# One Gram matmul per sample, and one copy of 128 partitions per PSUM bank, in a recommendation tower

## The chip, the cores and the metric

The kernel runs on one core of one Trainium2 chip. The metric is the device time of one execution in microseconds (us). The engines named below are TensorE (PE for its matmuls, PEld for the loads of its stationary operand, written LDWEIGHTS), VectorE (DVE), ScalarE (ACT), GpSimd (POOL) and SyncE (SP). They run their own instruction streams and meet at semaphores.

## The reference

A batch of 2048 samples is looked up in 26 embedding tables of 128 columns. Each sample then has 27 vectors: its dense features and its 26 rows. All 351 pairwise dot products of them, with the dense features ahead and once more behind, go through a perceptron of widths 607, 512, 256 and 1. Cut to what matters:

```python
e = jnp.stack([tbl_0[ids[:, 0]], ..., tbl_25[ids[:, 25]]], axis=1)             # 2048 x 26 x 128
combined = jnp.concatenate([dense_features[:, None, :], e], axis=1)            # 2048 x 27 x 128
interactions = jnp.einsum('bnd,bmd->bnm', combined, combined)
z = jnp.concatenate([dense_features, interactions[:, _TRIU_I, _TRIU_J]], axis=1)
h = jnp.concatenate([z, r_dense_features], axis=1)
h = jnp.maximum(h @ W_top1 + b_top1, 0.0)
h = jnp.maximum(h @ W_top2 + b_top2, 0.0)
y = h @ W_top3
```

## The kernel before

The batch is worked in 8 groups of 256 samples, each of 2 tiles of 128 (GROUPS, TILES). Groups 0 and 1 and the last two are written out, the four between run in a loop of two turns of two groups (over_groups, line 278).

Seven tables of 1000 rows are looked up by TensorE: DVE compares the ids with row numbers (line 621) and TensorE multiplies the resulting one-hot columns with the table, held in two parts (line 391). The other 19 tables are gathered by indirect DMAs that POOL issues one table and one tile at a time (line 364), 304 in all, into a ring of four tiles of rows. Before it refills a place of the ring POOL waits until TensorE has transposed the tile that was there (line 358). TensorE transposes the 19 gathered blocks of a tile in five batches q (turn_rows, line 405), ACT copies each batch out of PSUM into `features` (line 533). `features` holds for each of the 256 samples 32 columns of 128 partitions: 5 of padding, the dense vector, 26 rows.

The Gram step (products_of, lines 409 to 429) takes four samples at a time. Their 4 x 32 = 128 columns are the stationary operand, and 4 x 26 = 104 of the same columns are the moving one. Only the four 32 x 26 blocks on the diagonal of the 128 x 104 result are wanted. Four such matmuls (w) fill one PSUM bank, eight banks (r) make a tile, and the banks come from a ring of four (gram_ring: two named gram_ps, two named mlp_ps). copy_products (line 235) takes the wanted blocks out: four copies of 32 partitions for each bank, one for each sample j of the quads, since the blocks stand at different columns on each 32 partitions. By GRAM_SIDE, DVE copies bank r = 1 and 5 of a tile and ACT the other six (line 247 is inside copy_products for both). A bank is used again when its copy is done (gram_copied).

From `products` DVE turns pieces of 32 x 32 (turn_products, line 644: 26 instructions a tile), TensorE transposes those into rows of pairs (line 441), and the layers follow (lines 450, 452, 458, 463). The MLP of a group runs between the lookups of the next one. The order on TensorE is written out by hand in AFTER_UNIT and for_tiles. In a middle group it is: the lookups of units 0 to 6 with the MLP steps of the group before and the first tile's transposes in between, layer3 last (line 463, a stationary operand of one column); then bank r = 0 of the first tile, a batch of transposes of the second tile, bank 1, a batch, and so on through five batches; then banks 5 to 7; then the eight banks of the second tile. In the last group ("late" in for_tiles) the first tile's eight banks come first, then all five batches, then the second tile's eight banks; the last group's own MLP stands at the end (lines 489 to 520), where ACT's copies of the last banks and DVE's 26 pieces come ahead of it.

An fp32 matmul of the source stands in the trace as two pairs of LDWEIGHTS and MATMUL, called passes here.

Of the kernel before, what the change touches and what calls it, by code (L numbers as in the profile page):

```python
# [30 lines left out]
NODES = TABLES + 1  # L31
# [5 lines left out]
QUAD = 4  # L37
SLOT = P // QUAD
PAD = SLOT - NODES
# [60 lines left out]
def build(nc, dense_cols, ids_rows, ids_cols, tables, w1, w2, vectors, y):  # L100
# [5 lines left out]
    with ExitStack() as ctx:  # L106
        def sb(name, shape, dt=F32):
            return ctx.enter_context(nc.sbuf_tensor(name, shape, dt))
# [4 lines left out]
        def sem(name):  # L113
            return ctx.enter_context(nc.semaphore(name))
# [20 lines left out]
        features = sb("features", [P, GROUP, SLOT])  # L135
# [5 lines left out]
        products, by_sample, by_pair = (work[:, sum(widths[:i]):sum(widths[:i + 1])] for i in range(3))  # L141
# [4 lines left out]
        products = products.rearrange("p (n g) -> p n g", g=GROUP // QUAD)  # L146
# [14 lines left out]
        gram_ring = gram_ps + mlp_ps  # L161
# [38 lines left out]
        gram_copied = [sem("gram_copied_act"), sem("gram_copied_dve")]  # L200
# [25 lines left out]
        def gram_copies(side, r):  # L226

            return sum(GRAM_SIDE[n % 4] == side for n in range(r))
# [6 lines left out]
        def copy_products(engine, copy, side, group, s, r, first):  # L235

            if GRAM_SIDE[r % 4] != side:
                return
            engine.wait_ge(gram_done, (group * 2 + s) * QBANKS + (r + 1))
            if first and s == 0 and gram_copies(side, r) == 0:  # L240
                engine.wait_ge(lo_ready, NO)
            g = s * (TILE // QUAD) + 4 * r
            for j in range(QUAD):

                part = slice(j * SLOT, (j + 1) * SLOT)
                src = gram_ring[r % 4][part, 0:4 * QUAD * (NODES - 1)].rearrange("p (w i m) -> p i m w", w=4, i=QUAD)[:, j, :, :]
                ev = copy(products[part, :, g:g + 4], src)  # L247
            ev.then_inc(gram_copied[side], 1)

        def for_tiles(late, turn, multiply, between=lambda: None):  # L250

# [122 lines left out]
        def _(pe):  # L374
# [34 lines left out]
            def products_of(group, s, r, first):  # L409

                tile = group * 2 + s
                if r == 0:
                    pe.wait_ge(rows_copied, tile * TGROUPS + TGROUPS)
                    if s == 0:
                        pe.wait_ge(lookup_copied, group * NO + NO)
                        pe.wait_ge(dense_copied, group + 1)
                if not (first and s == 0 and r < 4):

                    side = GRAM_SIDE[r % 4]
                    pe.wait_ge(gram_copied[side], tile * gram_copies(side, QBANKS)  # L420
                               + (gram_copies(side, r + 1) - gram_copies(side, 4)))
                if s == 0 and r == 3 and not first:
                    pe.wait_ge(y_copied, group)
                for w in range(4):
                    c = s * TILE + (4 * r + w) * QUAD
                    mm = nc.tensor.matmul(gram_ring[r % 4][:, w * QUAD * (NODES - 1):(w + 1) * QUAD * (NODES - 1)],  # L426
                                          features[:, c:c + QUAD, :], features[:, c:c + QUAD, PAD:SLOT - 1],
                                          start=True, stop=True)
                mm.then_inc(gram_done, 1)

            def step(turn, odd, kind, n, first):
# [64 lines left out]
            for c in range(ZSLICES):  # L496
                pe.wait_ge(products_turned, (TILES - 1) * (NODES - 1) + TURNED_BY[c])
                for b in range(BLOCKS):
                    mm = nc.tensor.transpose(last_pairs[c][0:ZROWS[c], b * P:(b + 1) * P],
                                             by_sample[:, b, ZAT[c]:ZAT[c] + ZROWS[c]], ident[:])  # L500
                mm.then_inc(step_done["pairs"], 1)
            for c in range(ZSLICES):
                pe.wait_ge(pairs_copied, group * ZSLICES + (c + 1))
                for m in range(H1 // P):
                    mm = nc.tensor.matmul(last_layer1[m][:, 0:GROUP], w1z[0:ZROWS[c], c, m * P:(m + 1) * P],  # L505
                                          by_pair[0:ZROWS[c], c, :], start=False, stop=(c == ZSLICES - 1))
                    if c == ZSLICES - 1:
                        mm.then_inc(step_done["layer1"], 1)
            for c in range(H1 // P):
                pe.wait_ge(h1_ready, group * (H1 // P) + (c + 1))  # L510
                for m in range(H2 // P):
                    mm = nc.tensor.matmul(last_layer2[m][:, 0:GROUP], w2s[:, c, m * P:(m + 1) * P], h1[:, c, :],  # L512
                                          start=(c == 0), stop=(c == H1 // P - 1))
                    if c == H1 // P - 1:
                        mm.then_inc(step_done["layer2"], 1)
            for c in range(H2 // P):
                pe.wait_ge(h2_ready, group * (H2 // P) + (c + 1))
                mm = nc.tensor.matmul(last_layer3[0:1, 0:GROUP], w3s[:, c:c + 1], h2[:, c, :],
                                      start=(c == 0), stop=(c == H2 // P - 1))
# [3 lines left out]
        def _(act):  # L523
# [37 lines left out]
            def body(turn, odd, first, last):  # L561
                group = turn * 2 + odd
                for u in range(NO):
                    if u == 0 and early(turn, odd):
                        act.wait_ge(gram_done, group * (2 * QBANKS))
                    act.wait_ge(one_hot_used, group * NGRAN + used_by[u])
                    nc.scalar.copy(features[:, :, PAD + 1 + NG + u], lookup_columns(odd, u))\  # L567
                      .then_inc(lookup_copied, 1)
                    if first and u + SPLIT_AHEAD < NO:
                        upper_part(u + SPLIT_AHEAD)  # L570
                    for kind, n in after_unit(u, turn, odd):
                        if kind == "rows":
                            copy_rows(group, 0, n)
                        else:
                            step(group - 1, kind, n, (at_start(turn) and odd == 1), None)
                    if u == NO - 2:
                        act.wait_ge(dense_t_landed[odd], turn * 16 + 16)
                        nc.scalar.copy(features[:, :, PAD].rearrange("p (b g j) -> p b j g", b=BLOCKS, j=QUAD),
                                       dense_t[:, odd, :].rearrange("p (b j g) -> p b j g", j=QUAD, g=BLOCK)
                                       ).then_inc(dense_copied, 1)  # L580
                for_tiles(at_start(turn) or last, lambda s, q: copy_rows(group, s, q),
                          lambda s, r: copy_products(act, nc.scalar.copy, 0, group, s, r, first))
# [145 lines left out]
```

## Time and profile before

| what | value |
|---|---|
| time, median of 3 executions | 431.6 us (431.16 to 433.89) |
| span of the profiled execution | 431.5 us |
| busy PE / PEld / DVE / ACT / POOL | 372.4 / 344.1 / 243.9 / 209.2 / 297.7 us |
| mean granted TensorE clock | 0.972 of 2.4 GHz |

The span goes from the first to the last instruction of the profiled execution; the page gives no other time of it. A busy time is a union of records, so overlapped matmuls count once, and the ends of matmuls are modelled. A mean duration of a matmul or of a load is longer than the spacing at which they follow one another, since they overlap: what a stream of them costs is read from starts.

### The profile page before, as it was taken

Reading aid. Unit: us, or ns where it says so; the run is one execution under the profiler, and the core shown is the slowest. Engines: PE = TensorE matmul, PEld = TensorE weight load, DVE = VectorE, ACT = ScalarE, POOL = GpSimd, SP = SyncE. Lnnn points to the kernel's source line nnn. Section 1 sums busy time; section 2 is a strip of 40 time slices with the busy share of each in tenths; the row PEclk is TensorE's granted clock in tenths of the full one; section 3 lists DMA queues with packets and bytes.
Section 4 is the critical chain, followed back from the end, with each engine's and each line's share of the span. In section 5 each row is a group of like instructions: output and inputs, shape, how many; then the busy total and the mean of one; then the engine's idle time right before and its main releaser. Section 6 shows DMA issues by size and latency. Waiting matters only on the chain.

```text
span 431.5 us, 8423 instructions
## 1 busy us (share of the span) xinstructions
PE 372.4 (86%) x2688; PEld 344.1 (80%) x2688; DVE 243.9 (57%) x1011; ACT 209.2 (48%) x609; POOL 297.7 (69%) x344
## 2 busy tenths in 40 slices
PE   0775987997958999998989999998989988999887
PEld 0765987876857998897978988897989888898765
DVE  4996568008592049930979059911996069911360
ACT  2442626345632377443843377434843466435732
POOL 4777777777777777777777777777777777774000
PEclk9996998999897999999999999999999999999989
DMA  7995242122233223232323323322223212121000
GB/s 204 257 261 163 72 100 54 51 66 69 71 70 84 65 55 90 68 88 61 81 67 87 78 55 85 76 84 56 78 65 98 67 50 55 51 56 37 2 0 0
DMA packets 20842, 34.27 MB, mean 79 GB/s; under 512 B 6261, under 2 KB 14333, under 8 KB 20807
## 3 DMA queue, kind: packets, MB, share of 16 engines
q0 software_dynamic: 9728, 19.94, 18.3%
q1 hardware_dynamic: 10882, 13.68, 11.9%
q10 hardware_dynamic: 196, 0.24, 0.3%
q8 instruction: 16, 0.26, 0.3%
q14 instruction: 20, 0.16, 0.1%
HBM read 33.82 MB, written 0.01 MB: 78 GB/s over the span
## 4 chain that ended last, share of the span: by engine, by line
POOL 64%; issue 20%; PE 11%; DMA 2%; ACT 1%; DVE 1%; POOLq 0%
POOL rows L364 62%; PE gram_ps L426 2%; PE lookup_ps L391 2%; DMA index<-in_ids_cols 1%; PE mlp_ps L426 1%; PE mlp_ps L452 1%; POOL carrier L362 1%; ACT work L247 1%; DVE work L644 1%; PE rows_ps L405 1%; PE mlp_ps L458 1%; PE lookup_ps L505 1%; PE mlp_ps L505 1%; POOL index_now L359 1%; PE rows_ps L512 1%
## 5 line engine op out<-in xcount | busy, mean ns | idle before, releaser
L364 POOL DMA_INDIRECT rows<-in_tbl,index_now x304 | 289.2, 951 | 90.1 <-issue 87.9
L621 DVE TENSOR_SCALAR one_hot<-ids_all,row_number 125x256 fp32r<-125x256 int32 x448 | 139.0, 385 | 12.1 <-DMA ids_all<-in_ids_rows 6.6
L391 PE MATMUL lookup_ps<-one_hot,part_hi 125*128 125x256 f32 x448 | 118.7, 302 | 18.0 <-DVE part_lo L601 10.5
L391 PE MATMUL lookup_ps<-one_hot,part_lo 125*128 125x256 f32 x448 | 112.9, 290 | 0.0
L391 PEld LDWEIGHTS lookup_ps<-one_hot,part_hi 125*128 125x128 f32 x448 | 89.4, 200 | 19.2 <-issue 15.9
L391 PEld LDWEIGHTS lookup_ps<-one_hot,part_lo 125*128 125x128 f32 x448 | 89.3, 199 | 0.5
L426 PE MATMUL gram_ps<-features 128*128 128x104 f32 x512 | 65.8, 276 | 8.5 <-DVE work L247 5.4
L247 ACT COPY work<-mlp_ps 32x104 f32<-32x104 f32 x256 | 60.4, 236 | 25.7 <-PE mlp_ps L426 22.2
L426 PEld LDWEIGHTS gram_ps<-features 128*128 128x128 f32 x512 | 60.8, 192 | 13.8 <-DVE work L247 6.2
L405 PE MATMUL rows_ps<-ident,rows 128*128 128x128 f32 x304 | 48.3, 293 | 26.2 <-DMA rows<-in_tbl,index_now 24.4
L652 DVE COPY y_row<-mlp_ps 1x256 f32<-1x256 f32 x7 | 4.3, 608 | 109.3 <-PE mlp_ps L463 109.3
L567 ACT COPY features<-lookup_ps 128x256 f32<-128x256 f32 x56 | 33.7, 612 | 65.8 <-PE lookup_ps L391 65.8
L533 ACT COPY features<-rows_ps 128x512 f32<-128x512 f32 (+1 forms) x80 | 47.0, 603 | 37.1 <-PE rows_ps L405 36.2
L426 PE MATMUL mlp_ps<-features 128*128 128x104 f32 x512 | 63.0, 274 | 0.0
L405 PEld LDWEIGHTS rows_ps<-ident,rows 128*128 128x128 f32 x304 | 37.0, 151 | 31.7 <-issue 13.6
L644 DVE STREAM_TRANSPOSE work<-work 128x32 f32<-128x32 f32 x416 | 57.3, 196 | 7.6 <-issue 2.1
L426 PEld LDWEIGHTS mlp_ps<-features 128*128 128x128 f32 x512 | 60.1, 192 | 0.0
L247 DVE COPY work<-gram_ps 32x104 f32<-32x104 f32 x128 | 33.5, 262 | 43.3 <-PE gram_ps L426 41.6
L452 PE MATMUL mlp_ps<-work,w1z 120*128 120x256 f32 (+1 forms) x168 | 41.0, 378 | 0.0
L247 ACT COPY work<-gram_ps 32x104 f32<-32x104 f32 x128 | 30.2, 236 | 16.4 <-PE gram_ps L426 14.9
L452 PEld LDWEIGHTS mlp_ps<-work,w1z 120*128 120x128 f32 (+1 forms) x168 | 31.8, 189 | 4.6
L557 ACT ACTIVATE work<-mlp_ps,columns 128x256 f32<-128x256 f32 x30 | 14.2, 474 | 32.9 <-PE mlp_ps L452 32.9
(50 smaller groups left out, 171.9 us busy)
## 6 DMA issues: line engine op xcount, KB each, us to landing
ids_all<-in_ids_rows SPq DMA_DIRECT2D x49, 128.0 KB, 3.1
rows<-in_tbl,index_now POOLq DMA_INDIRECT x304
rows<-in_tbl SPq DMA_DIRECT2D x4, 448.0 KB
work<-in_tbl SPq DMA_DIRECT2D x3, 448.0 KB
dense_t<-in_dense_cols SPq DMA_DIRECT2D x8, 128.0 KB, 2.3
ids_all<-in_ids_rows SPq DMA_DIRECT2D x1, 768.0 KB, 8.9
w2s<-in_w SPq DMA_DIRECT2D x1, 512.0 KB
w1z<-in_w SPq DMA_DIRECT2D x2, 240.0 KB
```

Source lines behind the costliest of these rows:

```text
L247: ev = copy(products[part, :, g:g + 4], src)
L364: nc.gpsimd.indirect_dma_start(rows[:, slot, i, :], None, tables[f], bass.IndirectOffsetOnAxis(ap=index_now[:, slot, i:i + 1], axis=0),).t ...
L391: mm = nc.tensor.matmul(out, table[:, c, :], one_hot[:, g % ONE_HOT_SLOTS, c - part[0], :], start=(c == 0 and table is part_hi[u]), stop=( ...
L405: mm = nc.tensor.transpose(rows_ps[(s * TGROUPS + q) % 2][:, (n % 4) * P:(n % 4 + 1) * P], rows[:, slot, n, :], ident[:])
L426: mm = nc.tensor.matmul(gram_ring[r % 4][:, w * QUAD * (NODES - 1):(w + 1) * QUAD * (NODES - 1)], features[:, c:c + QUAD, :], features[:, ...
L452: mm = nc.tensor.matmul(out, w1z[0:ZROWS[c], c, n * P:(n + 1) * P], by_pair[0:ZROWS[c], c, :], start=False, stop=(c == ZSLICES - 1))
L505: mm = nc.tensor.matmul(last_layer1[m][:, 0:GROUP], w1z[0:ZROWS[c], c, m * P:(m + 1) * P], by_pair[0:ZROWS[c], c, :], start=False, stop=(c ...
L533: nc.scalar.copy(features[:, s * TILE:(s + 1) * TILE, PAD + 1 + n0:PAD + 1 + n1], rows_ps[(s * TGROUPS + q) % 2][:, 0:(n1 - n0) * P].rearr ...
L557: nc.scalar.activation(h1[:, n, :], src, ACT.Relu, bias=b1s[:, n:n + 1]).then_inc(h1_ready, 1)
L567: nc.scalar.copy(features[:, :, PAD + 1 + NG + u], lookup_columns(odd, u))\
L621: ins = nc.vector.tensor_scalar(one_hot[:, g % ONE_HOT_SLOTS, c - part[0], :], ids_all[0:ROWS, u, :], row_number[0:ROWS, kind, c:c + 1], N ...
L644: nc.vector.transpose(by_sample[:, s, at:at + SLOT], products[:, n, s * BLOCK:(s + 1) * BLOCK]).then_inc(products_turned, 1)
```

## The change

The Gram product of each sample becomes a matmul of its own. Sample j of a quad has its 32 columns as the stationary operand, 26 of them as the moving one, and writes partitions 32 j to 32 j + 31 of the bank, at columns 26 w to 26 w + 25. A bank holds the same 16 samples as before, in 104 columns in place of 416, and with the wanted blocks of all four j at the same columns, so that one copy of 128 partitions takes them out. Nothing else is touched: banks, ring, sides, semaphores and their counts stay.

```diff
-            for j in range(QUAD):
-
-                part = slice(j * SLOT, (j + 1) * SLOT)
-                src = gram_ring[r % 4][part, 0:4 * QUAD * (NODES - 1)].rearrange("p (w i m) -> p i m w", w=4, i=QUAD)[:, j, :, :]
-                ev = copy(products[part, :, g:g + 4], src)
-            ev.then_inc(gram_copied[side], 1)
+            src = gram_ring[r % 4][:, 0:4 * (NODES - 1)].rearrange("p (w m) -> p m w", w=4)
+            copy(products[:, :, g:g + 4], src).then_inc(gram_copied[side], 1)
...
                 for w in range(4):
                     c = s * TILE + (4 * r + w) * QUAD
-                    mm = nc.tensor.matmul(gram_ring[r % 4][:, w * QUAD * (NODES - 1):(w + 1) * QUAD * (NODES - 1)],
-                                          features[:, c:c + QUAD, :], features[:, c:c + QUAD, PAD:SLOT - 1],
-                                          start=True, stop=True)
+                    for j in range(QUAD):
+
+                        mm = nc.tensor.matmul(gram_ring[r % 4][j * SLOT:(j + 1) * SLOT, w * (NODES - 1):(w + 1) * (NODES - 1)],
+                                              features[:, c + j, :], features[:, c + j, PAD:SLOT - 1],
+                                              start=True, stop=True)
                 mm.then_inc(gram_done, 1)
```

## Rows read from the trace of the kernel before

**Rows 1.** The page, the chain that ended last: shares of the span by engine.
```profile
POOL 64%; issue 20%; PE 11%; DMA 2%; ACT 1%; DVE 1%; POOLq 0%
```
**Rows 2.** The same chain in order of time (start us, us, what), where POOL hands over.
```profile
368.23 0.94 POOL rows L364
369.48 2.51 DMA rows<-in_tbl,index_now
372.91 1.89 PE lookup_ps L391 x16
```
**Rows 3.** Busy time by stretch: a middle group, then the last one up to its second Gram step.
```profile
core 0: us, PE busy (x) PEld busy (x) DVE busy (x) ACT busy (x) POOL busy (x), PEclk, DMA share, GB/s
322.80:371.00 48.20, 44.43 (x336) 41.69 (x336) 29.18 (x126) 24.98 (x76) 36.82 (x42) 1.00 0.26 67
371.00:405.00 34.00, 31.36 (x221) 28.33 (x220) 10.62 (x36) 17.63 (x49) 18.00 (x19) 1.00 0.15 39
```
**Rows 4.** Waits from 322.8 to 371: us in total, times, longest us.
```profile
PE rows_ps L405 <- DMA rows<-in_tbl,index_now: 2.6, 2, 1.6
...
PE gram_ps L426 <- DVE work L247: 1.2, 1, 1.2
```
**Rows 5.** Groups by line and form: count, busy us, mean ns, idle before.
```profile
L426 PEld LDWEIGHTS gram_ps<-features 128*128 128x128 f32 x512 | 60.8, 192 | 13.8 <-DVE work L247 6.2 <-ACT features L533 5.2 <-issue 2.3
L247 ACT COPY work<-mlp_ps 32x104 f32<-32x104 f32 x256 | 60.4, 236 | 25.7 <-PE mlp_ps L426 22.2
L247 DVE COPY work<-gram_ps 32x104 f32<-32x104 f32 x128 | 33.5, 262 | 43.3 <-PE gram_ps L426 41.6
L463 PE MATMUL mlp_ps<-work,columns 128*1 128x256 f32 x28 | 7.2, 378 | 0.0
L463 PEld LDWEIGHTS mlp_ps<-work,columns 128*1 128x1 f32 x28 | 1.8, 82 | 3.0 <-issue 1.2
```
**Rows 6.** Timeline of the last group (start us, us, engine, line, instruction).
```profile
393.40 1.86 PEld L426 LDWEIGHTS gram_ps<-features 128*128 128x128 f32 x16 [0.44 <-ACT features L533]
393.58 0.94 POOL L364 DMA_INDIRECT rows<-in_tbl,index_now  x1 [0.30 <-issue]
399.93 1.98 ACT L247 COPY work<-mlp_ps 32x104 f32<-32x104 f32 x8 [0.59 <-PE mlp_ps L426]
400.52 0.91 PEld L405 LDWEIGHTS rows_ps<-ident,rows 128*128 128x128 f32 x8
400.63 1.04 PE L405 MATMUL rows_ps<-ident,rows 128*128 128x128 f32 x8
401.94 1.09 ACT L533 COPY features<-rows_ps 128x512 f32<-128x512 f32 x2
...
405.14 1.86 PEld L426 LDWEIGHTS gram_ps<-features 128*128 128x128 f32 x16 [0.91 <-ACT features L533]
411.68 1.98 ACT L247 COPY work<-mlp_ps 32x104 f32<-32x104 f32 x8 [0.59 <-PE mlp_ps L426]
412.28 0.73 PEld L495 LDWEIGHTS lookup_ps<-dense_t,w1d 128*128 128x128 f32 x4
413.69 3.67 DVE L644 STREAM_TRANSPOSE work<-work 128x32 f32<-128x32 f32 x26 [0.57 <-ACT work L247]
```
**Rows 7.** Timeline around a matmul with a stationary operand of one column (line 463).
```profile
199.12 0.27 PE L405 MATMUL rows_ps<-ident,rows 128*128 128x128 f32 x1
199.32 0.09 PEld L463 LDWEIGHTS mlp_ps<-work,columns 128*1 128x1 f32 x2 [0.17 <-issue]
199.32 1.02 PE L463 MATMUL mlp_ps<-work,columns 128*1 128x256 f32 x4
```
**Rows 8.** Busy time by stretch around a fall of the granted clock; columns as in Rows 3.
```profile
414.40:417.80 3.40, 1.73 (x10) 0.89 (x9) 2.85 (x21) 0.74 (x2) 0.00 (x0) 1.00 0.00 0
417.80:421.20 3.40, 3.40 (x10) 2.69 (x9) 0.00 (x0) 0.37 (x1) 0.00 (x0) 0.50 0.00 0
```

## The prediction, as put on record before the changed kernel ran

> **What bounds the kernel now.** I read the chain that ended last first. Most of it is POOL [rows 1]: it issues gather after gather, 0.94 us each with 0.30 of issue between [rows 6], and the chain leaves it only when tile 14's rows land at 372.0, 2.8 us after their last gather ended at 369.2 [rows 2]. From there on the chain is TensorE's, and the kernel ends 59.5 us later. So there are two regimes. Before 372 TensorE only has to keep up with POOL; after 372 what TensorE takes, the kernel takes.
>
> Second view, busy time by stretch. In a middle group TensorE is busy for 44.4 of 48.2 us, and in the last one up to its second Gram step for 31.4 of 34.0 [rows 3]. The last group is therefore TensorE's own, and a middle group has some 3.8 us to spare. The waits say where: 2.6 us for gathered rows, 1.2 us for DVE's copy of a Gram bank [rows 4]. DVE copies late because it makes one-hot columns first. This spare time is the figure that matters most below: a longer Gram step costs nothing in the middle up to it, and all of the excess beyond it.
>
> Third view, the timeline of the last group. The first Gram step starts at 393.40 and its eight banks are through at 400.52, when the transposes start: 7.12 us, 0.89 a bank, 64 passes at 111 ns [rows 6]. The second one goes from 405.14 to 412.28, the same. Between the two ACT paces: the first transposes are done by about 401.2, but ACT is busy with Gram copies until 401.91 and starts on the rows at 401.94. Behind the second, ACT's copies end at 413.66 and DVE's 26 pieces start at 413.69: the tail starts when the last copy ends. Tile 15's last gather ends at 394.5, so by the 2.8 us of tile 14 its rows are there at 397.3, before TensorE wants them at 400.5.
>
> **What the change removes.** Of four copies a bank one is left. A copy of 32x104 takes 236 ns on ACT and 262 on DVE [rows 5]; the new one has the same 104 elements on each partition, on 128 partitions. I take 240 and 260; a partition is a lane, and the row nearest to it in elements is the old copy. ACT loses 288 copies or 68 us, DVE 96 or 25 us. Nearly all of that is worth nothing, since ACT waits for TensorE in the Gram step (the copies idle for PE, [rows 5]). Two places pay. Between the Gram steps of the last group ACT can start on the rows at about 401.2 in place of 401.94: 0.7 us, as long as the step before keeps its length. At the end the last bank needs one copy instead of two banks' worth of queue: the matmuls are done about 412.5, the copy would end about 412.8 in place of 413.66: 0.9 us. Together 1.6 us. In a middle group DVE's late copy shortens by 0.8 us, which only adds to spare time that is there already.
>
> **What it adds.** Each pass becomes four: 32 a bank in place of 8, each a load of 32 columns and a matmul of 26. The columns add up to what they were: 4 x 32 = 128 loaded, 4 x 26 = 104 streamed. So with p for the new spacing a bank costs 32 p, and the question is only p. No stationary operand of 32 columns with a short matmul is in the trace, so I bound it.
>
> From above: no pass is ever shorter than now, p = 111 ns [rows 6]. From below: none of the load is seen, if column groups work side by side, p near 10 (taken as an end only, about a tenth of today's spacing).
>
> Between them rows say what a pass is made of. A load of 128 columns lasts 192 ns, one of 1 column 82 [rows 5]: 110 ns for 127 columns, 0.87 each, 28 ns for 32. The spacing of 111 now is thus the load's 128 columns with about nothing on top. Matmuls of 256 columns with a load of one column follow at (1.02 - 0.378) / 3 = 0.214 us [rows 5, 7], 0.84 ns a column, 22 ns for 26. Loads overlap the matmul before. The longer of the two then sets the spacing: 28 ns, and with the few ns that a pass can have over its columns I take p = 31. I choose it because both kinds of row scale with columns and the fixed parts that they leave are small. A bank is then 32 x 31 = 0.99 us, 0.10 more than 0.89, and 16 banks of a group 1.6 us more.
>
> **Narrow and wide.** The only narrow stationary operand, that of layer3, starts its matmul 0.20 us after the start of the transpose before it, with 0.17 us in which the load waits for nothing [rows 7]; eight transposes take 1.04 us at 0.27 each, so they normally follow at 0.11 [rows 6]. I count 0.09 us for a change between widths. In a middle group the Gram banks alternate with five batches of transposes: ten more changes, 0.9 us. In the last group two more, 0.2 us.
>
> No row here is short enough to show a floor for one instruction. The Trainium skill, TensorEngine Tiling, section Instruction Overhead, gives each matmul about 60 cycles and says not to take the tiling from a dimension that is already small, which 26 columns are. At 2.4 GHz 60 cycles would be an estimate of 25 ns, under my 31, so for matmuls alone the sum stays; if loads had the same and took their turn, a pass would be 50 ns and the kernel at 484 us.
>
> **The sum.** Middle groups: 1.6 + 0.9 = 2.5 us more, against 3.8 of spare time: hidden, little left. Were that cover gone, each of the five groups 2 to 6 would add its excess. Last group: +1.6 for 16 banks, +0.2 for the changes of width, -1.6 for copies: +0.2 us. On the span of 431.5 that is 431.7; the median is 0.1 above the span, so 431.8, **432 us**. In general T = 430.1 + g + 5 x max(0, g + 0.9 - 3.8), with g = 16 x (32 p - 0.89).
>
> **Rivals.**
>
> *A. Load and matmul take turns (slower).* If narrow loads no longer hide behind matmuls, or each instruction has a floor of its own, p = 28 + 22 = 50 ns. For it: no pair in these rows follows in less than 0.11 us, so a floor below that would not show. Against it: loads overlap matmuls in every row. Then g = 11.4, TensorE falls behind POOL, and T = 430.1 + 11.4 + 5 x 8.5 = 484. It decides from p = 34, where g passes 2.9 and the spare time is gone. Floors from 37 to 60 ns give 444 to 515.
>
> *B. Nothing shrinks (slower).* p = 111: g = 42.6, 430.1 + 42.6 + 5 x 39.7 = 671. Against it stand the two rows of loads, which scale.
>
> *C. The clock falls (slower).* The granted clock went from 1.00 to 0.50 (2.4 to 1.2 GHz) at 417.8, after a stretch in which TensorE was busy for 1.7 of 3.4 us [rows 8]. If the chip takes the small matmuls for little work, they stream at half speed, p = 44: g = 8.3, 430.1 + 8.3 + 5 x 5.4 = 465, and the work behind each step is slow for a while too. Against it: the records would still fill the step.
>
> *D. Column groups side by side (faster).* The four samples of a quad go to different partitions of the bank. If their loads and matmuls run at once, p is 10 to 20. At 15 the first Gram step of the last group is through at 397.2, when the rows of tile 15 land; ACT starts on them 3.9 us earlier, the second step is 3.3 us shorter and the last copy 0.9 earlier: 431.5 - 8.1 + 0.2 = 424. At 10 it is 422; less than that the landing forbids in the first step. Faster by 1% needs p = 22. Nothing in this trace shows two passes at once.
>
> The Trainium skill, TensorE: Matmul & The Clock Gate, Part 3, reports that matmuls whose outputs lie on different 32 partitions run concurrently, 2.38 times as fast for three with long moving operands. By that rule case D would hold; no run shown here bears it out.
>
> **How the numbers follow.** About 1%, 4.3 us, is what a measurement of this kernel can tell from no change: its three runs span 2.7. Chances: the forecast, p from 22 to 34, 0.37; A 0.30; B 0.05; C 0.08; D 0.20. The forecast's own range is 427 to 436. Both signs hold most of the chance together, so the wide range is needed: 423 leaves out the end of D (0.04), 500 leaves out floors above 55 ns and B (0.16). Faster by over 1%: D and the low edge of the forecast, 0.22. Within: 0.35. Slower: A, B, C, 0.43.
>
> **What would show it.** Spacing of the Gram passes: 31 ns, a bank 1.0 us; at 50 or more A, under 22 D. The first Gram step of the last group: 8 us, not 7.1. Copies of 128x104 near 240 ns, 96 on ACT and 32 on DVE. Waits of TensorE for gathered rows in a middle group: shorter than 2.6 us but there; if they are gone, the middle groups are TensorE's and the time is well above 436. ACT's first rows copy right behind the first transposes. POOL still unbroken up to its last gather; if it waits for transposes, TensorE is more than two tiles behind. The clock at 1.00 in the Gram steps; at 0.50 C. The forecast fails first at p: 1 ns of it is 0.5 us in the last group, and 3 us once the spare time is used up.

## The result, and the profile after

The changed kernel takes 426.03 us (median of 4, 424.82 to 426.22) beside 431.69 us for the kernel before on the same chip (median of 4). The ratio is 0.9855, 95% interval 0.9825 to 0.9884: faster by 1.45%, beyond the 1% that the chances took as the bound. 432 had been forecast, no change. In two later sessions the same kernel gave 0.9918 [0.9886, 0.995] and 0.9918 [0.989, 0.9946]; over the three the gain is 0.8 to 1.5%, or 5.7, 2.7 and 4.0 us between the medians.

The page of the profiled run (424.82 us, span 423.0) shows the engines, the queue that brings instructions, the chain's shares, and the groups of loads and copies (count, busy us, mean ns, idle before and its cause):

```profile
PE 330.8 (78%) x5760; PEld 293.0 (69%) x5760; DVE 214.8 (51%) x915; ACT 142.3 (34%) x321; POOL 296.4 (70%) x344
...
q8 instruction: 47, 0.77, 0.8%
...
POOL 65%; issue 21%; PE 9%; DMA 2%; DVE 1%; ACT 1%; POOLq 0%
...
L424 PEld LDWEIGHTS mlp_ps<-features 128*32 128x32 f32 x2048 | 29.6, 119 | 27.2 <-issue 25.7
...
L424 PEld LDWEIGHTS gram_ps<-features 128*32 128x32 f32 x2048 | 25.8, 118 | 24.7 <-issue 16.6
...
L244 ACT COPY work<-mlp_ps 128x104 f32<-128x104 f32 x64 | 15.7, 246 | 51.8 <-PE mlp_ps L424 50.6
...
L244 DVE COPY work<-gram_ps 128x104 f32<-128x104 f32 x32 | 8.1, 252 | 32.6 <-PE gram_ps L424 32.5
```

Three readings. The chain is still POOL's, at 65% where it was 64% [rows 1], and TensorE's part of it shrank from 11 to 9%. The one copy of 128 partitions takes 246 ns on ACT and 252 on DVE, 96 and 32 of them, where 240 and 260 were taken. And the new loads have a kind of idle time that hardly stood in the old group [rows 5]: "issue" (nothing that the profile shows was waited for), 25.7 and 16.6 us, against 2.3.

The last group in the timeline of loads (start us, us, engine, line, instruction, idle before):

```profile
392.75 0.65 PEld L424 LDWEIGHTS gram_ps<-features 128*32 128x32 f32 x64 [0.33 <-ACT features L531]
...
394.61 0.53 PEld L424 LDWEIGHTS mlp_ps<-features 128*32 128x32 f32 x46
397.59 0.26 PEld L424 LDWEIGHTS mlp_ps<-features 128*32 128x32 f32 x18 [2.45 <-issue]
397.89 0.86 PEld L401 LDWEIGHTS rows_ps<-ident,rows 128*128 128x128 f32 x8
399.22 0.92 PEld L401 LDWEIGHTS rows_ps<-ident,rows 128*128 128x128 f32 x8 [0.48 <-ACT features L531]
400.56 0.31 PEld L401 LDWEIGHTS rows_ps<-ident,rows 128*128 128x128 f32 x3 [0.41 <-ACT features L531]
401.78 0.65 PEld L424 LDWEIGHTS gram_ps<-features 128*32 128x32 f32 x64 [0.91 <-ACT features L531]
402.33 0.68 PEld L424 LDWEIGHTS mlp_ps<-features 128*32 128x32 f32 x64
402.92 0.68 PEld L424 LDWEIGHTS gram_ps<-features 128*32 128x32 f32 x64
403.50 0.34 PEld L424 LDWEIGHTS mlp_ps<-features 128*32 128x32 f32 x26
405.95 0.43 PEld L424 LDWEIGHTS mlp_ps<-features 128*32 128x32 f32 x38 [2.12 <-issue]
406.42 0.73 PEld L493 LDWEIGHTS lookup_ps<-dense_t,w1d 128*128 128x128 f32 x4
```

The rows from 401.78 on hold the two main facts. Two banks, 64 passes, start 0.55 to 0.59 us apart: 9 ns a pass, where 31 was forecast. Then nothing for two microseconds, and no operand, bank or semaphore that the profile shows to be waited for. The first step takes 5.14 us and the second 4.64, against 7.12 and 7.14 before [rows 6]; without its pause either would be about 2.6.

Where the time came from, measured from the landing of tile 14's rows (372.03 in the profile of before, 370.06 here; the other 2.0 of the 8.5 us between the two spans stands ahead of it, mostly in the first 33 us, where POOL's first gather starts 0.75 us sooner and its second tile 2.5):

| part of the last group | before | after | difference |
|---|---|---|---|
| landing to first Gram step | 21.37 | 22.69 | +1.32 |
| first Gram step | 7.12 | 5.14 | -1.98 |
| between the steps | 4.62 | 3.89 | -0.73 |
| second Gram step | 7.14 | 4.64 | -2.50 |
| last matmul to DVE's 26 pieces | 1.41 | 0.42 | -0.99 |
| pieces to the end of the span | 17.79 | 16.16 | -1.63 |
| sum | 59.45 | 52.94 | -6.51 |

The first and the last line are the clock's; the four between are the change's, -6.2 us. The first line is taken up below. For the last one, busy time by stretch, columns as in [rows 3]:

```profile
406.80:409.80 3.00, 3.00 (x11) 1.94 (x9) 2.92 (x23) 0.01 (x1) 0.00 (x0) 0.59 0.02 5
```

In the kernel before, the fall to 0.50 at 417.8 [rows 8] lies on the matmuls of the last MLP. Here a fall lies at 407.3 to 410.7, while DVE still turns the pieces. A kernel with wide matmuls and one copy a bank (below), whose clock stays at 1.00 there, needs 16.1 us too. So the -1.63 is where a fall came in one execution, not a gain of the change. The medians moved by less than 6.2 us; what takes the rest was not settled.

### The profile page after: what moved, and what is told of

The parts are those of the page before. It is cut to its first block, busy times and chain, and to the rows that moved or that the text cites. A ratio compares the mean times of both kernels' runs of the same rounds, so it can differ in the third digit from the quotient of the medians.

```text
span 423.0 us, 14183 instructions
## 1 busy us (share of the span) xinstructions
PE 330.8 (78%) x5760; PEld 293.0 (69%) x5760; DVE 214.8 (51%) x915; ACT 142.3 (34%) x321; POOL 296.4 (70%) x344
## 4 chain that ended last, share of the span: by engine, by line
POOL 65%; issue 21%; PE 9%; DMA 2%; DVE 1%; ACT 1%; POOLq 0%
POOL rows L360 63%; PE lookup_ps L387 2%; PE mlp_ps L450 1%; DMA index<-in_ids_cols 1%; PE rows_ps L401 1%; DVE work L642 1%; PE mlp_ps L456 1%; POOL index_now L355 1%; PE rows_ps L510 1%; PE mlp_ps L424 1%; POOL carrier L358 1%; PE lookup_ps L503 1%; PE mlp_ps L503 1%; DMA rows<-in_tbl,index_now 1%; PE gram_ps L424 1%
## 5 line engine op out<-in xcount | busy, mean ns | idle before, releaser
L387 PE MATMUL lookup_ps<-one_hot,part_hi 125*128 125x256 f32 x448 | 129.0, 320 | 21.0 <-DVE part_lo L599 10.4
L387 PE MATMUL lookup_ps<-one_hot,part_lo 125*128 125x256 f32 x448 | 122.1, 305 | 0.0
L387 PEld LDWEIGHTS lookup_ps<-one_hot,part_lo 125*128 125x128 f32 x448 | 97.2, 217 | 0.5
L424 PE MATMUL mlp_ps<-features 128*32 128x26 f32 x2048 | 36.9, 204 | 24.7 <-issue 23.6
L424 PEld LDWEIGHTS mlp_ps<-features 128*32 128x32 f32 x2048 | 29.6, 119 | 27.2 <-issue 25.7
L424 PE MATMUL gram_ps<-features 128*32 128x26 f32 x2048 | 32.2, 201 | 14.6 <-issue 9.7
L424 PEld LDWEIGHTS gram_ps<-features 128*32 128x32 f32 x2048 | 25.8, 118 | 24.7 <-issue 16.6
L244 ACT COPY work<-mlp_ps 128x104 f32<-128x104 f32 x64 | 15.7, 246 | 51.8 <-PE mlp_ps L424 50.6
L456 PE MATMUL mlp_ps<-work,w2s 128*128 128x256 f32 x112 | 25.4, 380 | 0.2 <-ACT work L555 0.2
L244 DVE COPY work<-gram_ps 128x104 f32<-128x104 f32 x32 | 8.1, 252 | 32.6 <-PE gram_ps L424 32.5
```

The costliest lines, as they stand in the source:

```text
L244: copy(products[:, :, g:g + 4], src).then_inc(gram_copied[side], 1)
L387: mm = nc.tensor.matmul(out, table[:, c, :], one_hot[:, g % ONE_HOT_SLOTS, c - part[0], :], start=(c == 0 and table is part_hi[u]), stop=( ...
L424: mm = nc.tensor.matmul(gram_ring[r % 4][j * SLOT:(j + 1) * SLOT, w * (NODES - 1):(w + 1) * (NODES - 1)], features[:, c + j, :], features[ ...
L456: mm = nc.tensor.matmul(out, w2s[:, c, n * P:(n + 1) * P], h1[:, c, :], start=(c == 0), stop=(c == H1 // P - 1))
```

## The experiments

**Is it the column groups?** A column group here is one of the four sets of 32 partitions of the bank that a matmul can write. The changed kernel with all four matmuls of a quad sent to the first 32 partitions of the bank: same loads, same columns, one column group. Four copies are needed for it.

```diff
-mm = nc.tensor.matmul(gram_ring[r % 4][j * SLOT:(j + 1) * SLOT, w * (NODES - 1):(w + 1) * (NODES - 1)],
+at = (w * QUAD + j) * (NODES - 1)
+mm = nc.tensor.matmul(gram_ring[r % 4][0:SLOT, at:at + NODES - 1],
...
+src = gram_ring[r % 4][0:SLOT, 0:4 * QUAD * (NODES - 1)].rearrange("p (w j m) -> p j m w", w=4, j=QUAD)
+for j in range(QUAD):
+    part = slice(j * SLOT, (j + 1) * SLOT)
+    ev = copy(products[part, :, g:g + 4], src[:, j, :, :])
+ev.then_inc(gram_copied[side], 1)
```

> The same four copies of 32 partitions as the run with four copies, but all Gram matmuls write partitions 0 to 31 of the bank, each at columns of its own (416 columns), so that all stationary operands stand in one column group. Theory 1 (the four column groups of the array work side by side, and that is why a pass costs 9 ns): passes follow each other at 28 to 32 ns, as the columns of load and matmul would have it, a bank takes 0.9 to 1.0 us, the Gram steps of the last group 7.2 to 8.2 us without a stall between instructions, and the time is 430 to 434. Rival (a narrow pass is this short wherever it stands): the same time as with four copies in four groups, 428.

Measured: 439.68 us, ratio 1.0185 [1.0133, 1.0236], above the 430 to 434 expected. Its second Gram step of the last group, timeline of matmuls, and the busy time of a middle group by stretch (columns as in [rows 3]):

```profile
411.63 2.21 PE L428 MATMUL gram_ps<-features 128*32 128x26 f32 x64 [0.68 <-ACT features L535]
413.68 2.19 PE L428 MATMUL mlp_ps<-features 128*32 128x26 f32 x64
415.71 2.19 PE L428 MATMUL gram_ps<-features 128*32 128x26 f32 x64
...
322.80:371.00 48.20, 48.01 (x742) 44.50 (x740) 29.26 (x131) 25.55 (x77) 36.77 (x43) 1.00 0.27 68
```

64 passes every 2.03 to 2.05 us: 32 ns. So the forecast's 31 was right for a pass in one column group and wrong for this kernel, which sends neighbouring passes to four. (Whether the array or the partitions of the bank tell them apart, no run separates.) Also, TensorE is now busy for 48.0 of 48.2 us in the middle group: the spare time is gone, and the kernel is slower than before, which the expectation had not seen (more on it at the end).

**Is it the copies?** Two halves. From the changed kernel, back to four copies a bank:

```diff
-copy(products[:, :, g:g + 4], src).then_inc(gram_copied[side], 1)
+for j in range(QUAD):
+    part = slice(j * SLOT, (j + 1) * SLOT)
+    ev = copy(products[part, :, g:g + 4], src[part])
+ev.then_inc(gram_copied[side], 1)
```

> The changed kernel with the copy part undone: four copies of 32 partitions for each bank again, out of the new places; the matmuls per sample stay. Theory 1 (the gain is TensorE's: passes of different column groups run side by side at about 9 ns, the copies by themselves are worth little): ACT needs 4 x 0.24 = 0.97 us for each of its six banks of a tile, 5.8 us, and so becomes the one that paces the Gram step; the step of the last group takes 6 to 6.5 us where the changed kernel shows 5.1 and 4.6, the time is 1.5 to 3 us above the changed kernel: about 428. Rival (the merged copy is what gained): back at the kernel before, 431 to 432.

And from the kernel before, the wide matmuls kept, with one copy of 128 partitions, which takes only the columns of the first sample of each quad:

```diff
-for j in range(QUAD):
-    part = slice(j * SLOT, (j + 1) * SLOT)
-    src = gram_ring[r % 4][part, 0:4 * QUAD * (NODES - 1)].rearrange("p (w i m) -> p i m w", w=4, i=QUAD)[:, j, :, :]
-    ev = copy(products[part, :, g:g + 4], src)
-ev.then_inc(gram_copied[side], 1)
+src = gram_ring[r % 4][:, 0:4 * QUAD * (NODES - 1)].rearrange("p (w i m) -> p i m w", w=4, i=QUAD)[:, 0, :, :]
+copy(products[:, :, g:g + 4], src).then_inc(gram_copied[side], 1)
```

> The kernel before with the copy part alone: wide matmuls of four samples, and one copy of 128 partitions per bank, which takes the 104 columns of the first sample of each quad for all partitions; three quarters of the Gram blocks are therefore those of other pairs of samples, the work of every engine but the copies is unchanged. The prediction's term for the copies: 0.7 us between the Gram steps of the last group and 0.9 us behind the second, 1.6 us in all: 430. Rival (copies are worth more, since DVE and ACT are freed in the middle groups too): 426 to 428.

Measured: narrow matmuls with four copies 427.96 us, 0.9919 [0.9889, 0.9948]; wide matmuls with one copy 429.57, 0.9946 [0.9916, 0.9976], that is -2.1 us on the 431.67 of before. The second agrees with the -1.6 of the forecast (0.9963 is inside the interval). Its timeline has the two places:

```profile
402.82 0.91 PEld L401 LDWEIGHTS rows_ps<-ident,rows 128*128 128x128 f32 x8
403.56 1.09 ACT L529 COPY features<-rows_ps 128x512 f32<-128x512 f32 x2 [0.19 <-PE rows_ps L401]
...
413.90 0.73 PEld L491 LDWEIGHTS lookup_ps<-dense_t,w1d 128*128 128x128 f32 x4
414.46 1.69 DVE L640 STREAM_TRANSPOSE work<-work 128x32 f32<-128x32 f32 x13 [1.65 <-ACT work L244]
```

ACT starts on the rows 0.74 us after the first transposes, where it was 1.42 [rows 6]; the pieces start 0.56 after the step, where it was 1.41: 1.5 us together. With narrow matmuls and four copies the time alone settles nothing, since the changed kernel itself gave 0.9855 and 0.9918. The timeline says more: ACT has no pause between banks.

```profile
397.27 0.98 ACT L246 COPY work<-gram_ps 32x104 f32<-32x104 f32 x4
398.27 1.99 ACT L246 COPY work<-mlp_ps 32x104 f32<-32x104 f32 x8
400.29 1.08 ACT L534 COPY features<-rows_ps 128x512 f32<-128x512 f32 x2
```

From the first Gram step to the pieces the kernel before needs 20.29 us, the copies alone make it 18.77, the narrow matmuls alone 17.79, both 14.09: 1.5 and 2.5 us each for itself, 6.2 together. In the profile of the narrow matmuls alone the clock was at 0.50 from 401.0 to 407.8, which is part of its 17.79; in a second profile of the changed kernel, with 3.4 us at 0.50 in this stretch, it is 14.61. So the halves can't be added up: the fast matmuls turn ACT's copies, hidden before, into the pace of the step, and are worth most of their time only with the short copies.

**What are the pauses?** Each Gram matmul issued twice, into the same place:

```diff
+for twice in range(2):
     mm = nc.tensor.matmul(gram_ring[r % 4][j * SLOT:(j + 1) * SLOT, ...
```

> The changed kernel with each Gram matmul issued twice, the second writing the same result over the first: 1024 TensorE instructions a tile in place of 512. Theory 1 (the idle time of some 2 to 2.8 us inside a Gram step is the fetch of instructions: 256 at a time, a new piece no sooner than 3.7 us after the one before was asked for): a tile has four pieces, so a Gram step takes 11 to 15 us with stalls at every 256th instruction, the fetch queue moves some 1.3 MB where it was 0.77, the middle groups become TensorE's, and the time is 470 to 520. Rival (the idle time has another cause, a semaphore or a bank not yet free, and does not grow with the number of instructions): 2.4 us more for each step, hidden in the middle groups, 429 to 432.

Measured: 522.36 us, 1.2113 [1.2033, 1.2193], just above the 470 to 520 expected. The row of the instruction queue in the page of the kernel before and in this one's, and loads of the last group in the timeline:

```profile
q8 instruction: 16, 0.26, 0.3%
...
q8 instruction: 79, 1.29, 1.0%
...
475.42 1.19 PEld L425 LDWEIGHTS mlp_ps<-features 128*32 128x32 f32 x108
478.71 0.24 PEld L425 LDWEIGHTS mlp_ps<-features 128*32 128x32 f32 x17 [2.10 <-issue]
...
478.87 1.39 PEld L425 LDWEIGHTS gram_ps<-features 128*32 128x32 f32 x109
482.18 0.34 PEld L425 LDWEIGHTS gram_ps<-features 128*32 128x32 f32 x17 [1.93 <-issue]
...
482.42 1.60 PEld L425 LDWEIGHTS mlp_ps<-features 128*32 128x32 f32 x109
485.93 0.40 PEld L425 LDWEIGHTS mlp_ps<-features 128*32 128x32 f32 x18 [1.91 <-issue]
```

A pause every 128 passes, whatever the bank: between 478.71 and the next pause stand 17 + 109 loads and two rows of one load each, 128 passes or 256 instructions, a load and a matmul for each. The passes take 1.5 us of the 3.47 from one resumption to the next and 1.8 of the 3.75, the second time at a granted clock of 0.50; the rest is waiting. In the changed kernel the pauses of the two last steps lie 18 + 19 + 218 = 255 recorded loads apart, two such pieces. The queue of instructions moved 16 packets in the kernel before, 47 in the changed one and 79 here, 16 KB each (0.77 MB / 47).

The trace of the queue's own packets settles what is waited for. Around the three resumptions shown (478.71, 482.18, 485.93) packets move from 476.29 to 477.24, from 479.83 to 480.76 and from 483.34 to 484.46: each resumption comes 1.4 to 1.5 us after a packet has ended, and the next packet starts 1.1 to 1.3 us after the resumption. In the whole execution TensorE stands 52 times for over 0.6 us inside a Gram step, and every time it resumes 1.2 to 1.6 us after the end of a packet. In the changed kernel packets end at 396.40 and 404.46 and TensorE resumes at 397.59 and 405.95.

So the stream of TensorE comes in pieces of 256 instructions, and in these rows a new piece is not there sooner than 3.5 us after the last: 1.0 us or more until its packet starts, 0.9 to 1.5 for the packet, 1.2 to 1.6 until TensorE runs. Before, 256 instructions held TensorE for about 14 us (128 passes at 111 ns); in one column group for 4.1 us (128 at 32 ns), and that kernel, with 47 packets too, shows no pause on "issue" in the two last steps. At 9 ns a piece is used up in 1.2 us.

**Does it go with the count of instructions?** Narrow matmuls in every other bank, wide ones with four copies (not shown) in the rest:

```diff
...
+if r % 2:
+    mm = nc.tensor.matmul(gram_ring[r % 4][:, w * QUAD * (NODES - 1):(w + 1) * QUAD * (NODES - 1)],
+                          features[:, c:c + QUAD, :], features[:, c:c + QUAD, PAD:SLOT - 1], start=True, stop=True)
+    continue
```

> The changed kernel with every other bank (r odd) as before the change: wide matmuls and four copies. A tile then has 320 TensorE instructions for its Gram step in place of 512, and the pieces of 256 are asked for at least 1.8 us further apart. Theory 1 (the pause inside a Gram step is the fetch of the next 256 instructions, 3.7 us after the one before was asked for): the fetch queue moves 35 or fewer packets in place of 47, the two steps of the last group take 4.7 to 5.5 us, of which 4.7 are matmuls (4 x 0.89 + 4 x 0.29) and little is pause; the slow banks cost nothing, since they run while the fetch does: 425 to 428, as the changed kernel. Rival (the pause comes from the width of the banks or the ring and stays at 2.0 to 2.5 us a step): 7 us a step, 430 to 433.

> The changed kernel again, on the same chip as the run beside it. Earlier medians were 426.0 and 429.6. If its spread comes from the clock after the wait for the rows of tile 14, the runs lie between 425 and 430 again, and its profile has the clock at 0.50 for 3.4 or 6.8 us after 369 or not at all, with the time from the landing to the first Gram step of the last group 21.4 us without a fall, 22.7 or 23.9 with one.

Measured: 429.34 us, 0.9965 [0.9944, 0.9987], above the 425 to 428 expected; the changed kernel beside it 426.96. Queue and first Gram step of the last group:

```profile
q8 instruction: 35, 0.57, 0.6%
...
395.51 0.35 PEld L436 LDWEIGHTS gram_ps<-features 128*32 128x32 f32 x32 [0.33 <-ACT features L543]
395.89 0.97 PEld L430 LDWEIGHTS gram_ps<-features 128*128 128x128 f32 x8
...
400.25 0.97 PEld L430 LDWEIGHTS mlp_ps<-features 128*128 128x128 f32 x8
401.12 0.91 PEld L408 LDWEIGHTS rows_ps<-ident,rows 128*128 128x128 f32 x8
```

The mechanism holds: 35 packets as expected, and no pause above 0.35 us in the two last steps. A step takes 5.6 us, just over the 4.7 to 5.5 expected. The sum does not hold: that is 0.5 to 1.0 us longer per step than with pauses. Four wide banks at 0.89 us and four narrow ones at 0.29 make 4.7, and the rest, 0.9 us over eight changes of width, is what the forecast of this run left out. The last bank's four copies let DVE start on the pieces only 1.94 us after the step. Fewer instructions bought with wide banks are no gain.

**Can the pauses be covered?** In the last group the rows' transposes were put between the banks of the first Gram step, so that TensorE has work that takes long per instruction there:

```diff
+LAST_ORDER = ([("gram", r) for r in range(4)] + [("rows", 0), ("rows", 1), ("gram", 4), ("rows", 2), ("gram", 5),
+                                                 ("rows", 3), ("gram", 6), ("rows", 4), ("gram", 7)])
...
+if last:
+    for kind, n in LAST_ORDER:
+        turn(1, n) if kind == "rows" else multiply(0, n)
+    for r in range(QBANKS):
+        multiply(1, r)
+    return
```

> The changed kernel; in the last group alone the five batches of transposes of the second tile stand between the last four banks of the first tile's Gram step (order: banks 0 to 3, batches 0 and 1, bank 4, batch 2, bank 5, batch 3, bank 6, batch 4, bank 7). Theory 1 (the first step stands still for 2.5 us at a boundary of 256 instructions while the rows of tile 15 have landed, so work put into that time is free): ACT starts on the rows at about 396.3 in place of 398.6, the second Gram step starts about 2 us earlier, the time is 423.5 to 424.5. Rival (the rows come too late, or the stall moves into the transposes): no change, 425 to 427.

Measured: 426.66 us, 0.9866 [0.9841, 0.9892], with the changed kernel at 429.56 in the same session; that is in the rival's 425 to 427, not in the 423.5 to 424.5 of the theory. The second step begins 6.41 us after the first, no longer 9.03, but takes 6.5 us up to the next work and 6.9 up to the pieces: it has two pauses now. From the first step to the pieces it is 13.33 us, against 14.09, 14.61 and 13.92 in the three profiles of the changed kernel. Instruction packets start at 398.71, 402.26, 405.71 and 409.72, 3.4 to 4.0 us apart through both steps: the stream bounds the two together, so most of what the new order gains in the first is paid in the second.

**The clock.** In the changed kernel TensorE stands for tile 14's rows. The middle group's waits, and the busy time by stretch around the landing:

```profile
PE rows_ps L401 <- DMA rows<-in_tbl,index_now: 6.2, 3, 3.1
...
366.40:369.80 3.40, 0.53 (x5) 0.33 (x3) 3.40 (x13) 1.08 (x3) 2.87 (x5) 1.00 0.22 58
369.80:373.20 3.40, 3.14 (x15) 3.14 (x16) 1.10 (x5) 0.86 (x2) 2.49 (x4) 0.50 0.17 39
```

TensorE was busy for 0.53 of 3.4 us, with a stand of 3.13 us up to the landing, and then the granted clock is 0.50, 1.2 GHz, just when its work sets the end of the kernel. In the repeated profile of the changed kernel the stand is 3.8 us and the fall lasts twice as long:

```profile
PE rows_ps L401 <- DMA rows<-in_tbl,index_now: 3.8, 1, 3.8
...
368.70:372.10 3.40, 0.60 (x6) 0.40 (x4) 3.40 (x12) 1.09 (x3) 2.57 (x6) 0.99 0.17 41
372.10:378.90 6.80, 5.81 (x25) 5.64 (x26) 3.25 (x11) 1.46 (x3) 5.28 (x6) 0.50 0.21 54
```

In the third it is 1.8 us, and behind this landing the clock stays at 1.00:

```profile
PE rows_ps L401 <- DMA rows<-in_tbl,index_now: 1.8, 1, 1.8
...
371.80:375.20 3.40, 2.56 (x22) 2.56 (x23) 2.45 (x10) 0.88 (x2) 2.73 (x3) 1.00 0.19 51
```

From the landing to the first Gram step the three need 22.69 us, 23.92 and 21.25. In the third, the half clock of the middle group's Gram step before had lasted until 367.1, in the first only until 363.0, so TensorE came later to the wait and stood less; that fits the three profiles and was not tested apart. To see whether the stand brings the fall, five matmuls without use were put into this wait, when the rows of the tile before are copied:

```diff
+if fill:
+    pe.wait_ge(rows_copied, tile * TGROUPS)
+    for _ in range(fill):
+        nc.tensor.matmul(rows_ps[(s * TGROUPS + q) % 2][:, 0:GROUP], w1d[:, 0:P], dense_t[:, 1 - odd, :], start=True, stop=True)
```

> The changed kernel once more, beside the three that follow on the same chip: 425 to 427 by all theories; it is the measure for them.

> The changed kernel; in the last group TensorE runs five matmuls of 256 columns (ten passes, 2.2 us, their result is overwritten) while it waits for the rows of tile 14. Theory (the granted clock fell to 0.50 at 369.8 because TensorE stood still for 3.1 us, and the lookups then cost 213 ns a pass where they cost 118): the clock stays at 1.00 from 370 on, the stretch from the landing to the first Gram step of the last group takes 21.4 us in place of 22.7, the time is 1.0 to 1.3 us shorter, 424.5 to 425. Rival (the small matmuls of the Gram steps themselves bring the clock down): it still falls, no change.

> The kernel with five matmuls in the wait for tile 14 again, beside the changed kernel on the same chip: by the clock theory the low end of the changed kernel's runs, 425 to 427, with less spread; by its rival (the earlier difference of 3 us was chance) the same median as the changed kernel.

Measured: 426.38 us (424.5 to 425 expected) beside 429.56 for the changed kernel (425 to 427 expected) in one session, 424.96 (425 to 427 expected) beside 426.96 in the other. The ratios to the kernel before are 0.9861 [0.9836, 0.9886] and 0.9861 [0.983, 0.9891], against 0.9918 both times: 0.6% less, at the edge of what the intervals separate, and the changed kernel's first session gave 0.9855 without these matmuls. The fall behind the landing is gone: landing to first Gram step is 21.25 us in both, as in the profile with no fall, and TensorE stands for 0.2 us. Busy time by stretch behind the landing:

```profile
372.20:379.00 6.80, 6.78 (x45) 6.34 (x46) 2.17 (x8) 2.42 (x5) 4.97 (x7) 1.00 0.18 48
```

But with the matmuls the clock falls later, at 399.7 or 399.4 for 3.4 to 6.8 us, between the Gram steps and in one profile into the second (in the second profile of the changed kernel it falls there too, at 402.8). From the landing to the end the two profiles need 52.64 and 52.44 us, the three of the changed kernel 52.95, 54.63 and 51.28. So the two profiles without a stand bear out that the fall behind the landing goes with it; that five matmuls shorten the kernel is not shown.

**Both together**, the interleaved rows and the five matmuls:

> Both: the order of the last group and the five matmuls during the wait. If the two gains are of different stretches of the last group they add: 422 to 423.5. If the earlier first Gram step only meets the landing of tile 15's rows (about 395.6), the second gain is lost: 423.5 to 424.5.

Measured: 425.92 us beside 432.23, 0.984 [0.9811, 0.9868], above both ranges expected. This is the lowest ratio of all runs, below the changed kernel's 0.9918 in the same session; from the five matmuls alone (0.9861), the order alone (0.9866) or the changed kernel's first session (0.9855) it can't be told apart. Its timeline of loads shows the limit that stays:

```profile
400.13 0.52 PEld L437 LDWEIGHTS mlp_ps<-features 128*32 128x32 f32 x48 [0.64 <-issue]
400.55 0.68 PEld L437 LDWEIGHTS gram_ps<-features 128*32 128x32 f32 x64
401.14 0.25 PEld L437 LDWEIGHTS mlp_ps<-features 128*32 128x32 f32 x16
404.14 0.73 PEld L437 LDWEIGHTS mlp_ps<-features 128*32 128x32 f32 x48 [2.74 <-issue]
```

48 + 64 + 16 = 128 passes, a pause, and the next piece.

## Why the prediction was wrong, point by point

- **The two regimes** held. POOL's gathers run unbroken (0.94 us with 0.30 between, up to the last), the chain leaves them at the landing of tile 14, and only the last group's part of the change shows in the time.
- **The step that failed is the choice of p.** The forecast built 31 ns from rows of loads and matmuls that stand in one place of the array, and took 10 as an end only. One column group gives 32 ns, four give 9. Rival D had the mechanism right; its 422 at p = 10 came out 4 us low, since it had no pauses in the steps. No row of before had two passes on different column groups; the question "which partitions does each of the four write?" was asked in D, and its answer, all different, should have carried more than 0.20. The Trainium skill, TensorE: Matmul & The Clock Gate, Part 3, says that such matmuls run concurrently; the runs agree, and for a load of 32 columns and a matmul of 26 the factor is 32 / 9, about 3.5. The Trainium skill, TensorEngine Tiling (Array Packing), Instruction Overhead, with its 60 cycles or an estimated 25 ns a matmul, fits the 32 ns of one column group and not the 9 ns across four.
- **What no rival had is the supply of instructions.** With 9 ns and nothing else the two steps would have been some 4.5 us shorter each. The pauses, 2.45 and 2.12 us here, took about half. The number of instructions was worked out (four passes for one) but priced only in columns; the page of the kernel before had the row that would have raised the question, the 16 packets of the instruction queue.
- **The spare time of a middle group was set too high.** 3.8 us were counted. In the changed kernel it did not matter, since the steps shrank: TensorE's wait for rows grew to 6.2 us, where it was to fall below 2.6 [rows 4]. But the kernel in one column group is the forecast's own case, at p = 32, and takes 439.7, where the formula gives some 432 to 434: TensorE has no wait left in the middle group and starts on tile 14 at 377.63. That tile's last gather ends at 370.62, so its rows are there by some 373.5 (2.9 us, as in the kernel before), and TensorE is about 4.2 us late. Its Gram passes cost 2.1 us a group more (16 banks at 1.02 in place of 0.89), the changes of width 1.25 more: 3.35, below 3.8. With 4.2 us late over five groups, an estimate of what could really be used is 3.35 - 0.85 = 2.5 us a group.
- **The change between widths** was 0.09 us and is 0.12: in one column group a bank and a batch of transposes between banks follow at 1.71 us, 32 x 0.032 + 4 x 0.11 = 1.46 without changes, and each has two. That is a small part of the same miss.
- **The copies** were right: -0.73 between the steps (forecast -0.7) and -0.99 behind the second (forecast -0.9) in the changed kernel, -0.7 and -0.85 alone.
- **Rival C** came in part. The clock does fall, in the Gram steps of every middle group and after the landing, but the rival gave it the small matmuls as cause. The kernel in one column group has as many of them and keeps 1.00 in the middle group; what comes before the falls looked at is a TensorE that stands in pauses, for DVE's copy or for rows (busy 1.54 of the 3.4 us before the fall at 356.1, 0.53 before that at 369.8). In the middle groups POOL hides it. In the last one it cost 1.3 us in one profile of the changed kernel, 2.6 in another and nothing in the third (against the 21.37 of before); whether that makes the scatter between 0.9855 and 0.9918 was not settled.
- **The base** of the sum was off by some 1.7 us. Time minus span is 1.8 us in runs where both are given (424.82 and 423.0; of before 432.69 and 430.9), so the profiled execution of the kernel before, with its span of 431.5, was by this estimate one of about 433.3 us and not of the median.

Left open: whether a loop body with fewer instructions would stay in place and need no new pieces (in the second turn of the loop over pairs of groups, 226.2 to 322.8, one instruction packet moves in the kernel before and 12 in the changed one); why the half clock lasts 3.4 us once and 6.8 another time; and what makes the changed kernel's median differ by 3.5 us between sessions. None of these was tried.

## What to carry to other kernels

Before costing small matmuls by their columns, look at which partitions neighbouring ones write: four that write different 32 of them ran 3.5 times as fast as four that wrote the same. Then count instructions against time: where 256 instructions of TensorE, here 128 load-and-matmul passes, last less than some 3.5 us, the stream sets the pace. And before taking spare time as a cover, see whether the gaps are where the longer step could fill them: at p = 32, which the forecast had nearly right, it would still have missed that this makes the kernel slower.

## What the runs showed of the hardware that was not expected

- Passes of a 32-column load and a 26-column matmul, float32, follow at 9 ns when four neighbours lie on four column groups, and at 32 ns in one.
- TensorE's instructions arrive 256 at a time, in packets of 16 KB. Where a piece is used up in 1.2 to 1.9 us, in the last steps of the changed kernel and of the doubled one, the engine stands for 1.6 to 2.5 us, marked "issue". It resumes 1.2 to 1.6 us after the end of a packet, and between neighbouring resumptions of the doubled kernel lie 3.4 us or more.
- In three executions of one kernel TensorE stood 3.1, 3.8 and 1.8 us before the same tile; a granted clock of 0.50 followed for 3.4 us, for 6.8, and not at all. At 0.50 lookups follow at 213 ns in place of 118.
- A copy of 128x104 out of PSUM takes 246 ns on ACT and 252 on DVE, one of 32x104 236 and 262 [rows 5]: four times the partitions cost 10 ns more on ACT and 10 ns less on DVE.
